# Moving the next tile's normalisation behind the projection's evictions on VectorE

**Profile.** The page is one execution under the profiler, slowest core; times in us unless marked ns, Lnnn a source line. Parts: engine busy times, 40 slices in busy tenths (PEclk is TensorE's granted clock), DMA queues, the critical chain, the costliest instruction groups (busy, mean ns, idle before and its releaser), DMA issues.

```text
span 6641.3 us, 83113 instructions; the slowest of 8 cores (6632.4 to 6641.3 us)
## 1 busy us (share of the span) xinstructions
PE 6324.4 (95%) x29144; PEld 2803.3 (42%) x29728; DVE 2360.7 (36%) x3947; ACT 1647.1 (25%) x2674; POOL 44.1 (1%) x85
## 2 busy tenths in 40 slices
PE   7778999999999999999999999999999999999998
PEld 3333444444444444444444444444444444444443
DVE  2332333433334333443324334233343323423234
ACT  3112222232221322223222222322223222232221
POOL 0000000000000000000000000000000000000000
PEclk9899999999999999999999999999999999999999
DMA  9996444444344434444443444444444344444443
GB/s 209 224 218 205 146 146 153 151 159 142 137 165 150 161 140 150 154 146 159 146 165 140 146 159 146 159 143 149 152 150 161 141 144 159 147 162 143 153 141 113
DMA packets 149777, 1035.18 MB, mean 156 GB/s; under 512 B 15488, under 2 KB 15488, under 8 KB 31872
## 3 DMA queue, kind: packets, MB, share of 16 engines
q1 hardware_dynamic: 133008, 939.62, 39.8%
q0 software_dynamic: 16368, 90.20, 7.1%
HBM read 996.22 MB, written 90.18 MB: 164 GB/s over the span
## 4 chain that ended last, share of the span: by engine, by line
PE 85%; DMA 7%; DVE 3%; ACT 3%; issue 2%; DVEq 0%; POOL 0%; ACTq 0%; SPq 0%; POOLq 0%
PE PS L223 82%; DMA ring<-wimg 5%; DMA wsc<-ring 1%; ACT sqscr L333 1%; PE PS L430 1%; PE PS L436 1%; DMA ring<-wsc 1%; DVE xntok L358 1%; PE PS L818 0%; DVE xtok L903 0%; PE PT L370 0%; ACT L684 0%; ACT L513 0%; ACT L535 0%; PE PT L894 0%
## 5 line engine op out<-in xcount | busy, mean ns | idle before, releaser
L223 PE MATMUL PS<-xnf,ring 128*128 128x512 bf16 x14056 | 3116.7, 380 | 64.7 <-DMA ring<-wimg 30.7
L223 PEld LDWEIGHTS PS<-xnf,ring 128*128 128x128 bf16 x14336 | 1393.5, 98 | 1751.8 <-issue 99.9
L223 PE MATMUL PS<-scr,ring 128*128 128x512 bf16 x4992 | 1129.1, 380 | 30.8 <-DMA ring<-wimg 15.6
L769 DVE TENSOR_TENSOR yacc<-yacc,PS 128x512 f32<-128x512 f32 x1024 | 691.5, 687 | 1206.1 <-PE PS L223 1204.3
L223 PE MATMUL PS<-hpre,ring 128*128 128x512 bf16 x4000 | 921.5, 380 | 10.7 <-DMA ring<-wimg 5.5
L223 PEld LDWEIGHTS PS<-scr,ring 128*128 128x128 bf16 x5120 | 496.6, 98 | 622.9 <-issue 44.8
L223 PEld LDWEIGHTS PS<-hpre,ring 128*128 128x128 bf16 x4096 | 381.9, 97 | 532.1 <-issue 91.9
L223 PE MATMUL PS<-tfc,ring 128*128 128x512 bf16 x2008 | 474.8, 397 | 73.1 <-DVE gate L718 66.9
L803 ACT ACTIVATE scr<-PS 128x512 bf16<-128x512 f32 x384 | 227.5, 597 | 1002.3 <-PE PS L223 992.0
L223 PE MATMUL PS<-gate,ring 128*128 128x512 bf16 x2008 | 442.6, 379 | 2.1
L903 DVE TENSOR_TENSOR xtok<-xtok,PT 128x1024 f32<-128x1024 f32 x64 | 73.8, 1216 | 838.6 <-PE PT L894 838.6
(11 more groups left out here) (101 smaller groups left out, 2177.3 us busy)
## 6 DMA issues: line engine op xcount, KB each, us to landing
ring<-wsc SPq DMA_DIRECT2D x810, 1024.0 KB, 4.8
ring<-wimg POOLq DMA_DIRECT2D x54, 1024.0 KB, 31.3
wsc<-ring SPq DMA_DIRECT2D x54, 1024.0 KB, 25.6
xtok<-x SPq DMA_DIRECT2D x16, 2048.0 KB, 10.3
y<-xtok POOLq DMA_DIRECT2D x16, 2048.0 KB, 8.1
cvec_sb<-cvec SPq DMA_DIRECT2D x1, 40.0 KB, 2.3
wrsb<-wrimg POOLq DMA_DIRECT2D x1, 16.0 KB, 9.6
```

Source lines behind the costliest of these rows:

```text
L223: nc.tensor.matmul(PS[0:mh, lo:lo + TT], la, ra, start=st, stop=sp)),
L769: (lambda oc=oc, lo=lo: nc.vector.tensor_tensor(yacc[:, oc * TT:(oc + 1) * TT], yacc[:, oc * TT:(oc + 1) * TT], PS[:, lo:lo + TT], ALU.add)),
```

**Starting point.**

| what | value |
|---|---|
| time, median of 2 runs | 6706.65 us |
| the two runs | 6646.62 and 6766.68 us |
| the profiled execution | 6642.79 us |
| span in the trace, slowest of 8 cores | 6641.3 us (6632.4 to 6641.3) |
| TensorE matmuls busy | 6324.4 us, 95% |
| VectorE busy | 2360.7 us, 36% |
| ScalarE busy | 1647.1 us, 25% |
| granted TensorE clock, mean | 0.987 to 0.988 |
| chain that ended last: TensorE, DMA, VectorE, ScalarE | 85%, 7%, 3%, 3% |

**Reference program.**

```python
xn = _layernorm(x, axis=-1)                      # 8 x 8192 x 1024
# attention-like path
p = xn @ in_proj_w.T; h, gate = p[..., :2048], silu(p[..., 2048:])
h = (causal_grouped_conv(h, conv_w) + conv_b) * gate
m = silu(layernorm(h) @ fc_w.T + fc_b) @ cproj_w.T + cproj_b
a = (m + h) @ out_w.T
# expert path: top 2 of 8 experts by softmax of two logits, and one shared expert
rw = top2_softmax(xn @ Wr + expert_bias)
f = sum_e rw[:, e] * ((silu(xn @ Wg[e]) * (xn @ Wu[e])) @ Wd[e])
f = f + (silu(xn @ Sg) * (xn @ Su)) @ Sd
out = x + a + f
```

**Patch.** The call that normalises the next tile's rows is taken from its place right after the statistics, and added after the loop of the 16 cp products and their evictions. The operations themselves, their number and their shapes are the same.

```diff
         if i + 1 < n_tiles:
             ln1_stats(i + 1)
-            ln1_apply_a(i + 1)
         p.add("vector", lambda: nc.vector.tensor_scalar_add(
             rsc[:, 16:20], rsc[:, 12:16], 1.0),
             reads=[R("rsc", 12, 16)], writes=[R("rsc", 16, 20)])
...
                  reads=[R("PS", lo, lo + TT), R("cvec_sb", 56 + oc, 57 + oc),
                         R("hbuf", oc * TT, (oc + 1) * TT)],
                  writes=[R("gate", oc * TT, (oc + 1) * TT)])
+
+        if i + 1 < n_tiles:
+            ln1_apply_a(i + 1)
 
         lo_t2 = next_bank()
```

**Predicted.** It took TensorE's cp waits for VectorE's late evictions as the limit: 15 times 3.5 us, 52 us, off the faster earlier run's 6646.6 us gives 6595 us, 8 times in 10 between 6580 and 6645 us.

**Outcome.** Faster: a run takes 1.2% less time than it did.

The changed kernel takes 0.9881 of the time of the kernel before, 95% interval 0.986 to 0.9902. The fastest executions are 6563.03 us and 6642.02 us. In the session of that second profile the kernel before took 6652.14 and 6654.64 us. The gain is thus about 79 us by the ratio, and 82 to 85 us in that session.

A forecast was written before the change was run, and what follows sets the result against it.

The forecast's parts named there:

- That TensorE waits in cp for VectorE, 4.5 us in each of 15 tiles: In cp, TensorE fills five PSUM banks, then waits for VectorE's first eviction: 66.9 us, about 4.5 us per tile.
- the first eviction comes 3.6 us earlier: In cp, routing operations start at 3144.3, not 3147.91, so the first eviction ends near 3146.4, not 3150.0.
- about 1 us of the wait stays in the tiles with the longer waits: In cp, tiles whose wait was 4.5 to 4.9 us keep about 1 us; the 3.4 us wait goes.
- the moved block costs nothing where it lands: The four normalisations after cp's last eviction cost 0; the expert matmuls and their reader come much later.
- The strongest way to the other side: Wait handed on to expert products or weights: 52 us given back plus 1 us per tile, ending at 6662 us.
- The sum, 15 times 3.5 us: Removed waits in cp over the 15 tiles with a next one: 52 us, or 0.8%.
- The tile chosen for the forecast: The tile shown in cp: 40 matmuls from 3137.95 to 3146.74, then 3.39 us idle until the first eviction.

The follow-up runs named there:

- that second profile: The changed kernel run again unchanged, for a profile at full clock: 6570.11 us.

**Why the prediction was right, and where it fell short.**

The prediction was 6595 us, 52 us less than before, with a range of 6580 to 6645 us and no change beyond 2%. The kernel became 1.2% faster, 79 us by the ratio: the direction was right, the size two thirds of the measured one. The changed kernel's fastest execution, 6563.03 us, lies below the low end of the range.

The main cause of the outcome: VectorE evicts the first banks of cp (the projection back) 3.7 us earlier in each of the 15 tiles that have a next one, since the next tile's normalisation no longer stands ahead of them. TensorE's waits for these banks fell from 66.9 to 11.2 us, and with the waits went the half-clock stretches that had followed 14 of the 15, another 30 us or so. The first tile's share does not show in the time, for there TensorE waits for weights in both kernels; over the 14 tiles behind it the gain is 79.8 us.

**That TensorE waits in cp for VectorE, 4.5 us in each of 15 tiles.** Right. The waits were 4.6 to 4.9 us in 12 tiles and 3.4 to 3.7 us in the three that entered cp 1.04 us later.

**That the first eviction comes 3.6 us earlier, because the block and its wait for ScalarE's result both go.** Right: 3.69 us in the trace, of which 2.98 us are the block and 0.70 us the wait.

**That about 1 us of the wait stays in the tiles with the longer waits, and none where it was 3.4 us.** Right: 0.91 us and none. ScalarE's squares for the next tile still end late, and the routing operations still stand between them and the first eviction.

**That the moved block costs nothing where it lands.** Right. With the block run in both places the kernel took 6652.62 us, the same as the kernel before (6652.14 and 6654.64 us), and in the trace of the changed kernel no engine waited for the products behind the block.

**The strongest way to the other side, that the wait is only handed on.** It did not happen from the second tile on: TensorE waited for no weights there, and its two next kinds of waits for evictions were 8.3 and 7.9 us over the run, where they had been 8.3 and 8.5 us. In the first tile it may have: the waits for weights, all of them there, rose from 51.8 to 53.9 us.

**The sum, 15 times 3.5 us.** This is the step that failed. As a count of idle time it was close: 3.7 us a tile, 55.7 us in all. But it was taken as the whole, as if TensorE went on at full rate when the bank came. The trace of before already had the contrary: behind a wait of 4.59 us the granted clock was 0.50 for 4.8 us, and the 86 matmuls took 22.10 us where they take 19.15 behind one of 0.91 us. These stretches cost about 30 us over 15 tiles, against 0 after. With VectorE left as late as it was and 12 filling matmuls put into each wait, the kernel took 6628.97 us, some 24 us less than the kernel before, though the real matmuls resumed as long after the start of cp as before: that part is the clock's and not the wait's. The tile chosen for the forecast, with a wait of 3.39 us, was the only one of the 15 in which the clock had held (in the 20 us behind each of the other waits the mean granted clock was 0.85 to 0.93). One tile was read as if it stood for all.

The Trainium skill, "TensorE: Matmul & The Clock Gate", Part 1, says that the array's clock is halved by default and that activity releases it; the trace agrees, with 0.50 behind a wait of 4.59 us and 1.00 some microseconds into the resumed work. By that rule a wait that lets the clock fall costs more than its own length; here it was about 30 us on top of the 66.9 us of waits.

With two of the four normalisations moved and two left, the kernel took 6618.96 us, not the 6587 us expected of that run: one early normalisation keeps the wait for ScalarE's result, and 9 of the 12 waits of 3.1 to 3.5 us still lowered the clock. What decides between the tiles of one run was not settled.

**What to carry to other kernels.**

An operation that nobody needs soon belongs behind the evictions that another engine is waiting for; when it is moved, the wait for its own operands moves with it, so count both (here 2.98 and 0.70 us). When TensorE stands for several microseconds, look at the granted clock and at the length of the same matmuls behind the wait as well: the wait's price is its idle time plus what the slow stretch costs, here 4.5 us and another 2 us for each of the 15 waits. Read more than one instance of a wait, and start with one that is typical.

**What the runs showed that was not expected.**

The fall of the clock is not a fixed function of the wait that precedes it. In the kernel before, one wait of 3.39 us left the clock at 1.00 and one of 3.38 us was followed by a stretch 2.9 us too long. With half the block moved, waits of 3.14 us went both ways; with the filling matmuls, waits of 2.0 to 2.3 us were still followed by a loss of 1.69 us in 5 tiles of 15. Waits of 1.23 us and less, in the changed kernel, never were.
